# Bias rows of the self-attention as three bf16 parts on three partitions, added by one matmul over 65 rows

### What does this kernel compute?

```python
# decoder layer, post-norm; x 16x56x256, ctx_2048 16x1500x256
x = _layernorm(x + attn(x))          # self-attention, 16 heads, 8 kv heads, top-k routing mask
x = _layernorm(x + xattn(x, ctx))    # cross-attention to 1500 context rows
x = _layernorm(x + ffn(x))           # ternary weights, quantised activations

# in attn:
q = (hidden_states @ Wq + bq)        # 256 columns
k = (hidden_states @ Wk + bk)        # 128 columns
v = (hidden_states @ Wv + bv)        # 128 columns
q = q * cos + rotate_half(q) * sin   # and k in the same way
```

### What does the change do?

The bias row in f32 is split into three bf16 parts: the rounded row, the rounded rest, and the rest of that. VectorE writes them on partitions 0, 32 and 64 of a zeroed bf16 tile of 65 partitions. The bias is added by one bf16 matmul over the 65 rows, with `warm_w` (bf16, all ones) as the other operand, in place of the f32 matmul over one row. VectorE does this in its opening, after its other fills and ahead of its wait for the constants.

```diff
+            bmid = early("bmid", [1, R_BO1], BF16)
+            bparts = early("bparts", [65, R_BO1], BF16)
...
+            brest = pT[0:1, 0:4, :].rearrange("p g n -> p (g n)")
...
+        bias_steps = sem("bias_steps")
...
                     te.matmul(S[2][:, 0:384], xTt[:, k, :], w1[:, k, :], start=k == 0, stop=False)
-                te.wait_ge(set_ones, 1)
-                te.wait_ge(brow_in, 16)
-                te.matmul(S[2][:, 0:384], ones[0:1, :], brow[0:1, 0:384], start=False, stop=True).then_inc(qk_ready, 1)
+                te.wait_ge(bias_steps, 6)
+                te.matmul(S[2][:, 0:384], warm_w[0:65, :], bparts[:, 0:384], start=False, stop=True).then_inc(qk_ready, 1)
...
-                                mm = te.matmul(o, ones[0:1, 0:SLOT], brow[0:1, R_BV1:R_BO1], start=False, stop=True)
+                                mm = te.matmul(o, warm_w[0:65, 0:SLOT], bparts[:, R_BV1:R_BO1], start=False, stop=True)
...
             ve.memset(vbd[:, :, :, :], 0.0).then_inc(set_zero, 1)
+            ve.memset(bparts[:, :], 0.0).then_inc(bias_steps, 1)
+            ve.wait_ge(brow_in, 16)
+            ve.wait_ge(bias_steps, 1)
+            ve.tensor_copy(bparts[0:1, :], brow[0:1, :]).then_inc(bias_steps, 1)
+            ve.wait_ge(bias_steps, 2)
+            ve.tensor_tensor(brest, brow[0:1, :], bparts[0:1, :], ALU.subtract).then_inc(bias_steps, 1)
+            ve.wait_ge(bias_steps, 3)
+            ve.tensor_copy(bmid[0:1, :], brest).then_inc(bias_steps, 1)
+            ve.wait_ge(bias_steps, 4)
+            ve.tensor_copy(bparts[32:33, :], bmid[0:1, :]).then_inc(bias_steps, 1)
+            ve.tensor_tensor(bparts[64:65, :], brest, bmid[0:1, :], ALU.subtract).then_inc(bias_steps, 1)
             ve.wait_ge(consts_in, 16)
             ve.tensor_scalar(nbr[:, :], kc[:, C_BR:C_BR + 1], -1.0, None, ALU.mult).then_inc(set_cols, 1)
```

### Where does the old version spend its time?

How to read it: one execution, slowest core, us unless ns; L and a number is a source line. 1 busy time by engine, 2 the same in 40 slices (tenths; PEclk the granted TensorE clock), 3 DMA queues, 4 the chain that set the end, 5 groups by cost and what they waited for, 6 DMA issues and landing times.

```text
span 97.8 us, 3680 instructions; the slowest of 8 cores (96.9 to 97.8 us)
## 1 busy us (share of the span) xinstructions
PE 89.0 (91%) x1614; PEld 69.6 (71%) x1614; DVE 63.4 (65%) x153; ACT 55.8 (57%) x99; POOL 18.6 (19%) x25
## 2 busy tenths in 40 slices
PE   5969999999999999999999999999999899988800
PEld 2335697899879988798788778799988755435700
DVE  5106996956341616669738699999697585877560
ACT  4103494795559968875765976885785620018300
POOL 7983690020054400000000000000000000350020
PEclk9999999999999999999999999999999999999996
DMA  0989999999995000000000000000000000000001
GB/s 14 293 176 271 315 295 283 277 350 322 316 244 206 8 10 0 0 7 0 7 0 7 7 0 7 0 7 7 0 7 0 7 0 0 0 7 0 0 0 47
DMA packets 2879, 8.54 MB, mean 87 GB/s; under 512 B 447, under 2 KB 1071, under 8 KB 2608
## 3 DMA queue, kind: packets, MB, share of 16 engines
q1 hardware_dynamic: 2792, 8.25, 28.6%
q10 hardware_dynamic: 72, 0.06, 0.2%
HBM read 8.20 MB, written 0.11 MB: 85 GB/s over the span
## 4 chain that ended last, share of the span: by engine, by line
PE 68%; issue 10%; DMA 10%; DVE 3%; POOL 2%; ACT 2%; SPq 1%; POOLq 1%; DVEq 0%; ACTq 0%
PE SC L617 16%; PE SC L653 13%; PE SC L622 13%; PE A L676 10%; DMA half<-in_ctx_0b 10%; PE A L622 5%; PE A L617 3%; POOL small L967 2%; ACT P L849 1%; PE A L694 1%; PE A L688 1%; PE SC L531 1%; PE SC L576 1%; PE SC L560 1%; PE SC L509 1%
## 5 line engine op out<-in xcount | busy, mean ns | idle before, releaser
L849 ACT ACTIVATE P<-SC,mbias,mscale 125x896 f32<-125x896 f32 (+1 forms) x25 | 25.3, 1066 | 11.1 <-PE SC L653 11.1
L1154 DVE TENSOR_SCALAR P<-P 125x896 f32<-125x896 f32 (+1 forms) x25 | 15.2, 607 | 11.5 <-ACT P L849 11.3
L653 PE MATMUL SC<-qbd,kst 32*125 32x112 f32 x384 | 13.7, 279 | 0.0
L967 POOL TENSOR_TENSOR small<-small,neg_half 128x1 f32<-128x1 f32 x4 | 2.2, 554 | 56.6 <-DVE small L1218 48.9
L676 PEld LDWEIGHTS A<-P,v 125*32 125x32 f32 x768 | 10.5, 110 | 3.2 <-issue 2.2
L676 PE MATMUL A<-P,v 125*32 125x56 f32 x768 | 12.4, 214 | 0.4 <-ACT v L814 0.3
L653 PEld LDWEIGHTS SC<-qbd,kst 32*125 32x125 f32 x384 | 11.6, 183 | 1.1 <-ACT P L849 0.2
L700 PE MATMUL SC<-warm_w 128*128 128x512 bf16 x37 | 9.9, 425 | 1.1 <-DVE warm_w L1036 1.1
L700 PEld LDWEIGHTS SC<-warm_w 128*128 128x128 bf16 x37 | 3.9, 107 | 6.1 <-issue 1.9
L622 PE MATMUL SC<-wv_hi,chi 128*125 128x256 f32 x36 | 7.6, 300 | 0.0
L811 ACT ACTIVATE kst<-SC,consts_sb 128x500 f32<-128x500 f32 x10 | 6.6, 673 | 0.8 <-PE SC L617 0.7
(11 more groups left out here) (196 smaller groups left out, 144.1 us busy)
## 6 DMA issues: line engine op xcount, KB each, us to landing
craw<-in_ctx_in SPq DMA_DIRECT2D x5, 500.0 KB, 10.0
up_raw<-in_w_up SPq DMA_DIRECT2D x1, 1024.0 KB, 15.6
down_raw<-in_w_down SPq DMA_DIRECT2D x1, 1024.0 KB, 17.5
rl<-in_rows_late SPq DMA_DIRECT2D x1, 640.0 KB, 11.4
first_sb<-in_first SPq DMA_DIRECT2D x1, 512.0 KB, 5.0
wo<-in_w_o SPq DMA_DIRECT2D x2, 256.0 KB, 10.8
half<-in_values SPq DMA_DIRECT2D x1, 506.0 KB, 7.6
wk_raw<-in_w_k SPq DMA_DIRECT2D x1, 256.0 KB, 9.6
```

The costliest lines, as they stand in the source:

```text
L653: mm = te.matmul(S[rg][0:CT, n:n + PAIR], kst[b][rows_g, r, CT * (i + h):CT * (i + h) + CT], qbd[rows_g, b, r, :, :], start=h == r == 0, s ...
L849: se.activation(o[:, g, :], S4[0:CT, g, n:n + HQ], ACT.Exp, bias=mbias[:, t:t + 1], scale=mscale[:, t:t + 1]).then_inc(p2_exp, 1)
L967: ge.tensor_tensor(o, of, power[:, :], ALU.pow).then_inc(pow_done, 1)
L1154: ve.tensor_scalar(part, part, EXP_MAX, EXP_MIN, ALU.min, ALU.max).then_inc(p2_clip, 1)
```

### How fast was the old version?

| | before |
|---|---|
| time, median of 2 runs | 99.54 us (99.51 to 99.56) |
| time of the profiled execution | 99.64 us |
| span of the profiled execution, slowest core | 97.8 us (cores 96.9 to 97.8) |
| granted TensorE clock, by core | 0.987 to 0.997 |
| busy: TensorE matmul | 89.0 us, 91% |
| busy: VectorE | 63.4 us, 65% |
| busy: ScalarE | 55.8 us, 57% |
| busy: GpSimd | 18.6 us, 19% |
| chain that ended last, by engine | PE 68%, issue 10%, DMA 10%, DVE 3% |

### Did it help?

Run time went up by 0.69%.

| | before | after |
|---|---|---|
| median of all timed executions | 99.74 us (26; 99.32 to 103.7) | 101.56 us (27; 99.51 to 103.18) |
| ratio, executions without a disturbed die | | 1.0069, 95% interval 1.0039 to 1.0100 |
| time of the profiled execution | 99.64 us | 101.94 us |
| spans of its cores | 96.9 to 97.8 us | 96.9 to 100.1 us |
| granted clock of its cores | 0.987 to 0.997 | 0.968 to 0.996 |

A forecast was written before the change was run, and what follows sets the result against it. The prediction took the first 12 us as bound by data, the transfer of the first context chunk's second half. Zero gain on the path and added passes ready before 7.27 summed to 0 us, so 99.5 us, range 99.1 to 99.9.

The forecast's parts named there:

- a sum of zero on the path: Whole kernel: products removed from TensorE and passes added on VectorE together change the time by 0 us, giving 99.5 us.
- the price of the copies on VectorE: VectorE's opening: at most 0.5 us for the fill, 2.9 to 3.5 for five passes, ready at 6.0 to 6.9.
- The row's landing: Bias row's transfer: landing near 7.0 us makes parts ready about 10.2, time about 101.5; slower by over 2%, chance 0.03.
- The slack: ScalarE, before its cast of the first context chunk's second half: 0.41 us idle until the transfer came.
- the gain in the products: TensorE's bias products: some 0.6 us freed before the rotation and 0.6 to 0.8 us in the values.
- the gain on the path: ScalarE's cast stays at 11.62 and the next products at 12.38, as the transfer sets them: zero gain.

### Why was the prediction wrong?

The prediction gave 99.5 us, 99.1 to 99.9, from a sum of zero on the path. The kernel took 101.56 us in the median of all executions (1.8% more than before; 0.7% by the ratio), above that range.

- **What failed: the price of the copies on VectorE.** The prediction put 0.5 us on the fill and 2.9 to 3.5 us on the five passes that split the bias row, ready at 6.0 to 6.9 us, before the bias product wants them. It took the durations of passes in the trace without looking at what GpSimd does beside them: two fills of 128x3072 from 0.98 to 6.2 or 6.5 us. A copy or cast on VectorE that meets such a fill stands still until it is over. One cast of 1x512 took 2.13 us on six of the eight profiled cores, another took 3.19 on the other two, where it takes 0.41 with the fill moved away; all five passes then take 2.6 us, less than was predicted. On five of the cores GpSimd's next instruction, a cast of 64x1024, held up one more pass (on three of them a copy of 0.28 us took 1.00). The parts came at 7.8 to 9.8 us. That is the main cause: with the same five passes written as sums of two tensors, which took 0.68 us each beside the very same fills, the chain ended at 6.83 and the kernel took 99.33 us, a ratio of 0.9952 (0.9919 to 0.9985) to the kernel before.
- The Trainium skill, SBUF — State Buffer, section "Who interferes with whom", says that copy, cast and scalar operations of VectorE can take both its port pairs, one of which is GpSimd's, and then whichever issues first holds it for the whole instruction; and that a VectorE instruction with two SBUF inputs contends only with a GpSimd instruction that reads SBUF. The traces agree on which instructions meet: the cast that ended 0.27 us after the fill, the sums that took 0.68 us under it, and the last sum of the rotation that took 1.60 us instead of 0.56 beside GpSimd's subtraction. On who goes first they leave it open: with the fill moved to 13 us, a scalar operation whose row begins 0.16 us before the fill's still ended after it, and on another core one that began 0.15 us before took 0.26 us.
- **The row's landing, the rival that the prediction named, was not it.** It supposed a bias row in at about 7 us. The first cast begins at 3.31 us, right behind the fill of its tile. Parts late by more than the slack are what happened, but for another reason. That the rival's 101.5 us lies so near the measured 101.56 is luck: it priced lateness alone, which made 0.8 us on a core at full clock, and had no term for the clock.
- **The slack was there, and larger than said; of the gain in the products one half was right.** The prediction had 0.41 us of slack at ScalarE's cast of the second half of the first context chunk, read on the slowest core. With the bias product at 7.87 to 8.6 us, 0.6 to 1.3 later than the 7.27 of that core, five of the six such cores still ended at 96.9 to 97.7; the sixth lost its clock. Beyond that there is a loss at full clock too: with the product at 9.48 a core ended at 98.5. The product of 384 columns went from 0.91 to 0.34 us, a gain of 0.57 where 0.6 was predicted; each of the two groups for the values went from 0.43 to 0.23, 0.4 us in all and not 0.6 to 0.8 (each group is two products, and 0.1 us had been taken for one).
- **The path was read on one core.** The prediction said that the gain on the path is zero, since ScalarE's cast of that half chunk waits for its transfer. In the profiled execution of the kernel before, it did so on two of the eight cores; on the other six the trace shows no such wait (on core 3 the cast began at 11.27 us, right behind ScalarE's work before it). With the sums the cast began at 9.74 to 10.71 us on the eight cores, with the kernel before at 10.14 to 11.62. So an earlier bias product does gain something, which fits the 0.5% of the version with sums; no run isolates it.
- **A second step was missing: the clock.** The prediction priced a late bias in its own microseconds. TensorE stood idle for 2.0 to 2.4 us ahead of the bias product on four of the eight profiled cores (0.8 to 1.1 on the others), and on two of the four the clock then fell to the lower level for some 3 us. Two cores with the bias product at 8.6 us ended at 97.7 with a full clock and at 99.0 with a lowered one; of those with it at 9.48 and 9.81 one kept its clock and ended at 98.5, the other lost it and ended at 100.1. With six products of no use put in front of the bias product, as late as it was, no clock under 0.983 was left in ten executions and the time was 100.47 us against 101.56 of the changed kernel (and 99.77 and 99.74 of the kernel before beside each): about 1.1 of the 1.8 us is the clock, by the difference of two medians from different runs, and perhaps more, as the six products cost something themselves.
- **With eight cores the median core does not count.** It moved from 97.4 to 97.7 us. But 67 of 224 core records were over 98.3 us where the kernel before had 4 of 152, and each launch ends with its slowest.
- The same chain can cost in another way, too: with it on VectorE unused and the f32 products kept, the kernel took 103.22 us, since on five of the eight profiled cores the last sum of the rotation met GpSimd's subtraction, which it hardly did in the changed kernel.

Open: what decides between the two fills which cast gets in, and why of two cores with about the same wait one keeps its clock and the other not.

### What carries over to other kernels?

Before adding work to an idle engine, read what its neighbour does in that stretch: on VectorE the form of an instruction (a copy, cast or scalar operation, or one with two tensors) and what GpSimd runs beside it can set the price, at the same number of elements. A slower form that does not wait can be the faster one: the chain with five sums of 0.68 us took 3.5 us, the one with copies and casts 2.6 us alone but 4.5 to 6.4 us beside GpSimd's work. And a long fill on GpSimd is not free because nobody reads it soon; moved to 13 us it held up a scalar operation for 5.46 us, and the kernel took 6.6% longer than before. Read all eight cores, not the slowest one alone: the wait on which this prediction rested was there on two of them.

### What did the runs show of the hardware?

- A cast over a single partition, 1x512, waits for a fill over 128 partitions until that is over: 2.13 and 3.19 us against 0.41. The scalar operation on 64x56 waited too: 5.46 us against 0.26.
- Between two fills issued back to back a waiting cast got in on six of eight cores and not on the other two, in the same execution of the same program. Where it got in, the two fills took 5.53 us in all instead of 5.25. The bias product began at 7.87 on core 1, where it got in, and at 9.48 on core 3, where it did not; 0.72 of these 1.6 us are a subtraction of core 3 that took 1.40 us instead of 0.68 beside GpSimd's cast.
- A VectorE instruction with two tensors in SBUF was slowed only beside a GpSimd instruction that reads: 0.68 us beside the fill, but 1.40 and 1.53 beside the cast of 64x1024.
- TensorE's clock fell to the lower level on one of two cores whose idle stretches before the bias product were 2.32 and 2.03 us, and on one of two with 2.24 and 2.40 us (the one with 2.40 kept it). In the run with the chain unused it fell after a stretch of 1.04 to 1.24 us before the rotation's product on three cores, and stayed full after 0.85 on one. The length of one idle stretch alone does not tell.
